# Attention stage: the low half of the turned rows behind the last division, the routing's scale ahead of the first

## The chip, the cores and the metric

The kernel runs on one core of a Trainium2 chip. The metric is the device time of one execution in microseconds (us), as the median of several runs.

## What is computed

The input is 16 batches of 256 tokens with 128 features. The reference is four residual layers: an attention over the heads of one token with a gated mixture of experts, then a causal attention with a routed mixture of experts:

```python
x = x + _L0_attn_ref(_layernorm(x, axis=-1), ...)
x = x + _L0_ffn_ref(_layernorm(x, axis=-1), ...)
x = x + _L1_attn_ref(_layernorm(x, axis=-1), ...)
x = x + _L1_ffn_ref(_layernorm(x, axis=-1), ...)
```

The change lies in the third layer and in the routing of the fourth. The third is causal self-attention with 16 heads of 64 features within each batch of 256 tokens:

```python
qkv = (x @ W_qkv + b_qkv).reshape(B, S, 3 * NUM_HEADS, HEAD_SIZE)
scores = jnp.einsum('bqhi,bkhi->bhqk', Q, K) / jnp.sqrt(jnp.float32(HEAD_SIZE))
probs = jax.nn.softmax(scores + mask, axis=-1)
vals = jnp.einsum('bkhi,bhqk->bqhi', V, probs)
return vals.reshape(B, S, NUM_HEADS * HEAD_SIZE) @ W_out + b_out
```

The fourth normalises the result, multiplies it by the router's weights (8 experts), takes the two best experts of each token and mixes their outputs by a softmax.

## The kernel before

The kernel has four stages, one behind the other with a barrier between them: statistics and preparation, the first layer, the causal attention (`stage_causal_attention`), and the mixture (`stage_mixture`). Each stage is a set of instruction lists, one for each engine, which run in the order in which they are written and meet only through semaphores (`wait_ge`, `then_inc`).

The causal attention works on one block of 256 tokens (one batch) at a time, on a pipeline of three blocks. `run` calls `step` for b from -1 to 15. In step b every engine goes over the 8 pairs of heads (u = 0 to 7) and does, for each pair, a piece of the attention of block b (flag `live`), a piece of the queries, keys and values of block b+1 (flag `prepare`), and between them pieces of the routing of block b-1 (flag `routed`, from b = 1 on). `more` says that there is a block b+2 (up to b = 13).

Matmuls in full precision are put together from high and low halves in a rounded format. The rows of a block are normalised, turned by TensorE into PSUM (`turn_x`, L1084, at the end of a step), copied by ScalarE as the high half (L1030), and VectorE takes the low half as the difference (`low_x`, L922). TensorE's first product of a step for the next block, `make_qk` for pair 0 (L1100), waits for this low half.

For the division of the softmax, TensorE makes the weighted values and the sums of the probabilities of a pair in one PSUM tile (`weigh_v`, L1164 and L1167), and VectorE divides (`divide`, L942 the reciprocal, L944 the product). The sums need the two halves of the probabilities added, which GpSimd does (`add_halves`, L1050), and `weigh_v` waits for it. VectorE also takes the row maxima of the next block's scores (`row_max`, L930 and L933).

The routing of block b-1 goes through step b as follows. In pair 0 VectorE adds the attention's output to the residual (L951) and takes the mean and variance (L687, L692); ScalarE makes the root (`roots`, L772, L775). VectorE makes the scale and shift from it (`scales`, L699 to L704, five instructions on 128x2). ScalarE writes the normalised rows of the two tiles, one at the end of pair 1 and one at the end of pair 2 (`normal_rows`, L782). The logits, the choice and the ranks follow in pairs 4 to 7. At the end of the step VectorE makes the gates (`weigh`, L740 to L746) and the positions of the rows (`positions`, L761 to L765), and GpSimd sends the rows to memory with four indirect DMAs (`scatter`, L843 and L846). GpSimd does that before its first `add_halves` of the next step, as its list says.

On ScalarE each pair begins with the exponential of block b's scores (L1002), then two rounded and two full copies of the queries and keys (L1009, L1013) and the copy of the values (L1016); L782 stands behind that copy, ahead of the next pair's exponential. On TensorE `make_v` of a pair (L1107) waits for the pair's first full copy (L1013).

Of the kernel before, what the change touches and what calls it, by code (L numbers as in the profile page):

```python
# [850 lines left out]
def stage_causal_attention(nc, x, mean, rstd, w, ident, ident_r, route, normalisation):  # L851

    with ExitStack() as ctx:
# [37 lines left out]
        with nc.Block() as block:  # L891
# [7 lines left out]
            def _(dve):  # L899
# [20 lines left out]
                def low_x(nb, j):  # L920
                    dve.wait_ge(s["x_hi_ready"], nb + 1)
                    nc.vector.tensor_tensor(x_lo[j][:], xT_ps, x_hi[j][:].bitcast(F32), ALU.subtract)\  # L922
                        .then_inc(s["x_ready"], 1)

                def row_max(nb, u):
                    dve.wait_ge(s["near_made"], PAIRS * nb + u + 1)
                    if u == 0:
                        dve.wait_ge(s["maxT_made"], nb)
                    dve.wait_ge(s["max_ready"], PAIRS * nb + u)
                    nc.vector.memset(held[:], 0.0)  # L930
                    for qt in range(TT):
                        for i in range(2):
                            last = nc.vector.tensor_tensor_reduce(  # L933
                                out=masked[:, i, qt, :], in0=near[:, i, qt, :], in1=w["mask_q"][:, qt, :], scale=-1.0, scalar=3.0e38,
                                op0=ALU.add, op1=ALU.min, accum_out=neg_max[:, qt, i, u:u + 1])
                    last.then_inc(s["max_ready"], 1)
# [15 lines left out]
                        .then_inc(s["x_done"], 1)  # L952

                def step(b, i, live, prepare, more, routed, first=False, half=0):
                    if prepare:
                        low_x(b + 1, 1 - i)
                    for u in range(PAIRS):
                        if routed and u == 0:
                            residual(b - 1)
                            route.statistics(dve, b - 1, s["x_done"])  # L960
                        if routed and u == 5:
                            route.take_logits(dve, b - 1, route_ps)
                        if prepare and u:
                            row_max(b + 1, u - 1)
                        if live and u:
                            divide(b, u - 1)
                        if routed and u == 1:
                            route.scales(dve, b - 1)
                        if routed and u == 5:
                            route.choose(dve, b - 1)  # L970
                        if routed and u == 6:
                            route.choose_more(dve, b - 1)
                        if more and u == PAIRS // 2:
                            normalised(b + 2)
                    if routed:
                        route.take_ranks(dve, b - 1, route_ps)
                    if prepare:
                        row_max(b + 1, PAIRS - 1)
                    if live:
                        divide(b, PAIRS - 1)  # L980
                    if routed:
                        route.weigh(dve, b - 1)
                        route.positions(dve, b - 1, 1 - i)
                    if live and not prepare:
                        residual(b)
# [3 lines left out]
                last.then_inc(s["xn_ready"], 1)  # L989
                dve.wait_ge(s["bias_made"], 1)  # L990
                nc.vector.tensor_tensor(w["bout"][:], w["bout"][:], y_ps[:, 0:D], ALU.add).then_inc(s["const_done"], 1)
                run(dve, step)

            @block.scalar
# [622 lines left out]
```

## Time and profile before

| what | value |
|---|---|
| median of 3 runs | 1441.49 us (1441.36 to 1445.21) |
| the profiled execution's own time | 1442.1 us |
| its span, first to last instruction | 1440.3 us |
| TensorE busy | 1177.1 us, 82% of the span |
| VectorE busy | 964.7 us, 67% |
| ScalarE busy | 728.8 us, 51% |
| GpSimd busy | 695.9 us, 48% |
| mean granted clock of TensorE | 0.928 of full speed |

The profile is of one execution. In its rows PE is TensorE (PEld its weight loads, which overlap its products), DVE is VectorE, ACT ScalarE and POOL GpSimd. A row of a timeline names the start, the length, the engine, the line of the kernel, the operation, and its output and input; a bracket at its end gives the idle time of the engine before it and what ended that. The attention stage lies between some 460 and 1208 us of the span, and the mixture stage follows. Instructions on one engine run in a pipeline, so the next may start somewhat before the one ahead has ended.

### The profile page before, as it was taken

To read this page: it belongs to the slowest core of one execution; us is meant where nothing else is said; L and a number is where in the kernel's file an instruction comes from. 1 tells how busy PE (TensorE), PEld (TensorE's weight loads), DVE (VectorE), ACT (ScalarE), POOL (GpSimd) and SP (SyncE) were. 2 spreads that over 40 slices of the span, in tenths; PEclk is the share of its full clock that TensorE was granted. 3 is DMA by queue.
4 is the path that set the end of the run, shared out by engine and by line. 5 is a ranking of instruction groups with operands and counts; after the bars stand their busy time and mean duration, and the time that the engine had idled before them with its cause. 6 is when DMAs were issued, how large, how long until landed. Compare 5 with 4: busy or idle time off the path is not lost. (4 is left out here: it accounts for less than half of the span.)

```text
span 1440.3 us, 26433 instructions
## 1 busy us (share of the span) xinstructions
PE 1177.1 (82%) x9574; PEld 961.2 (67%) x9574; DVE 964.7 (67%) x2726; ACT 728.8 (51%) x1534; POOL 695.9 (48%) x665
## 2 busy tenths in 40 slices
PE   0436999999981899999999999999999985499990
PEld 0115788888981677777777777777777763399990
DVE  1699988989417377777877778777787766322225
ACT  0224666666662456555565555655556532254440
POOL 0565545454102355565565655656556543155552
PEclk9857999999995599999999999999999998699995
DMA  9740000000000000000000000000000000355646
GB/s 332 297 181 1 1 0 0 0 0 1 1 1 0 0 2 1 9 8 9 1 9 9 9 8 2 8 9 8 9 1 9 9 9 8 123 202 195 209 150 190
DMA packets 48945, 72.91 MB, mean 51 GB/s; under 512 B 7341, under 2 KB 36224, under 8 KB 48192
## 3 DMA queue, kind: packets, MB, share of 16 engines
q1 hardware_dynamic: 43840, 61.16, 12.3%
q0 software_dynamic: 4992, 10.27, 2.1%
q8 instruction: 68, 1.11, 0.3%
q14 instruction: 45, 0.37, 0.1%
HBM read 22.24 MB, written 29.53 MB: 36 GB/s over the span
## 5 line engine op out<-in xcount | busy, mean ns | idle before, releaser
L942 DVE RECIPROCAL cau_recip<-cau_pv 128x256 f32<-128x256 f32 x128 | 224.8, 1756 | 107.0 <-PE cau_pv L1167 106.9
L1050 POOL TENSOR_TENSOR cau_both<-cau_probs 128x512 f32<-128x512 f32 x128 | 163.6, 1278 | 205.8 <-ACT cau_probs L1002 205.5
L1002 ACT ACTIVATE cau_probs<-cau_scores 128x1024 f32<-128x1024 f32 x128 | 130.8, 1022 | 149.7 <-PE cau_scores L1152 149.7
L933 DVE CUSTOM_DVE_ANT_0 cau_masked<-cau_near,all_w_c_mask_q 128x256 f32<-128x256 f32 x512 | 186.4, 420 | 24.4 <-issue 22.6
L1043 POOL TENSOR_TENSOR cau_qk_lo<-cau_qk_full,cau_qk_hi 128x256 fp32r<-128x256 f32 x256 | 182.7, 734 | 25.9 <-ACT cau_qk_full L1013 25.9
L551 PE MATMUL lat_mixed_ps<-w_b_w,lat_h 128*128 128x128 f32 x1024 | 139.4, 279 | 17.1 <-ACT lat_h L450 16.2
L1164 PE MATMUL cau_pv<-cau_probs,cau_v 128*64 128x256 f32 x1024 | 139.7, 394 | 4.4 <-POOL cau_both L1050 4.2
L551 PEld LDWEIGHTS lat_mixed_ps<-w_b_w,lat_h 128*128 128x128 f32 x1024 | 124.7, 191 | 25.7 <-ACT lat_h L450 25.7
L1009 ACT ACTIVATE cau_qk_hi<-cau_misc,all_w_c_bqk 128x256 fp32r<-128x256 f32 x256 | 121.4, 474 | 21.9 <-PE cau_misc L1102 21.9
L1389 POOL DMA_INDIRECT expert_rows<-top_y,top_dest x92 | 88.0, 957 | 89.4 <-DVE top_y L1321 68.1
L450 ACT ACTIVATE lat_h<-lat_h_ps,w_b_b 128x256 f32<-128x256 f32 x256 | 104.7, 475 | 46.5 <-PE lat_h_ps L543 45.2
L1013 ACT ACTIVATE cau_qk_full<-cau_misc,all_w_c_bqk 128x256 f32<-128x256 f32 x256 | 123.3, 482 | 0.1
L215 POOL TENSOR_TENSOR lat_weighted<-lat_scores,lat_v 128x2048 f32<-128x2048 f32 x16 | 72.3, 4519 | 86.1 <-ACT lat_scores L509 42.6
L221 POOL TENSOR_TENSOR lat_products<-lat_qk 128x2048 f32<-128x2048 f32 x16 | 74.7, 4666 | 74.2 <-DVE lat_weighted L215 56.9
L1100 PE MATMUL cau_misc<-cau_x_hi,cau_w_hi 128*128 128x256 f32 x256 | 77.4, 302 | 18.6 <-DVE cau_x_lo L922 18.1
L1321 DVE TENSOR_TENSOR top_y<-top_y_ps,top_wb 128x512 f32<-128x512 f32 x23 | 15.9, 692 | 112.5 <-PE top_y_ps L1426 112.5
L1164 PEld LDWEIGHTS cau_pv<-cau_probs,cau_v 128*64 128x64 f32 x1024 | 62.5, 137 | 41.0 <-POOL cau_both L1050 7.3
L1426 PEld LDWEIGHTS top_y_ps<-top_wb,top_h 128*128 128x128 f32 x736 | 85.6, 192 | 1.8
L1426 PE MATMUL top_y_ps<-top_wb,top_h 128*128 128x128 f32 x736 | 85.7, 275 | 0.0
L541 PE MATMUL lat_h_ps<-lat_x_hi,lat_w_hi 128*128 128x256 f32 x256 | 83.4, 326 | 0.0
L1141 PE MATMUL cau_scores<-cau_qk_hi 64*128 64x256 f32 x512 | 77.2, 297 | 0.8 <-ACT cau_probs L1002 0.8
L1167 PE MATMUL cau_pv<-cau_both,cau_ones 128*64 128x256 f32 x512 | 77.5, 381 | 0.0
(284 smaller groups left out, 3119.9 us busy)
## 6 DMA issues: line engine op xcount, KB each, us to landing
token_rows<-blank SPq DMA_DIRECT2D x26, 645.0 KB, 10.2
top_wa<-top_w SPq DMA_DIRECT2D x23, 512.0 KB, 3.9
top_wb<-all_w_d_wb SPq DMA_DIRECT2D x23, 322.0 KB, 2.5
top_rows<-token_rows SPq DMA_DIRECT2D x23, 258.0 KB, 3.1
top_back<-expert_rows SPq DMA_DIRECT2D x16, 256.0 KB, 5.1
all_w_d_wb<-in_d_wb SPq DMA_DIRECT2D x1, 2576.0 KB, 15.7
all_x<-in_x SPq DMA_DIRECT2D x4, 512.0 KB, 6.2
w_b_w<-in_b_w SPq DMA_DIRECT2D x2, 1024.0 KB
```

The lines of the kernel that those rows point to most:

```text
L450: last = nc.scalar.activation(h[:, e % 2, f, :], h_ps[:, e % 2, f, :], ACT.Gelu, bias=wf["b1"][:, at:at + 1])
L551: last = mm(mixed_ps[:, tile(t)], h[:, e % 2, f, tile(t)], wf["w2"][:, e * FT + f, :], start=False, stop=(e == E - 1 and f == FT - 1), ski ...
L933: last = nc.vector.tensor_tensor_reduce(out=masked[:, i, qt, :], in0=near[:, i, qt, :], in1=w["mask_q"][:, qt, :], scale=-1.0, scalar=3.0e ...
L942: nc.vector.reciprocal(recip[:], pv[u % 2][:, 1, :]).then_inc(s["recip_ready"], 1)
L1002: nc.scalar.activation(probs[:, u % 2], scores[:], ACT.Exp, scale=DH1 ** -0.5)\
L1009: nc.scalar.activation(qk_hi[:, f, :], misc[c][:, 0, :], ACT.Identity, bias=w["bqk"][:, f:f + 1]).then_inc(s["qk_hi_ready"], 1)
L1013: nc.scalar.activation(qk_full[:, c, :], misc[c][:, 0, :], ACT.Identity, bias=w["bqk"][:, f:f + 1]).then_inc(s["qk_full_ready"], 1)
L1043: nc.gpsimd.tensor_tensor(qk_lo[:, f, :], qk_full[:, c, :], qk_hi[:, f, :].bitcast(F32), ALU.subtract).then_inc(s["qk_lo_ready"], 1)
L1050: nc.gpsimd.tensor_tensor(both[:, u % 2], probs[:, u % 2, :, 0:T], probs[:, u % 2, :, T:2 * T], ALU.add)\
L1164: mm(pv[u % 2][rows(i), 0, :], v[i_v][:, kt, h * DH1:(h + 1) * DH1], probs[:, u % 2, i, kt * T:(kt + 1) * T], start=(kt == 0), stop=False, ...
L1389: nc.gpsimd.indirect_dma_start(out=ys, out_offset=bass.IndirectOffsetOnAxis(ap=dest[k % 4][:, t:t + 1], axis=0), in_=y[k % 2][:, t, :], in ...
L1426: last = mm(y_ps[:, k % 2, t, :], h[:, k % 2, f, t * P:(t + 1) * P], wb[k % 3][:, 0, f * D:(f + 1) * D], start=(f == 0), stop=(f == FT - 1))
```

## The change

Two calls move in VectorE's list of the attention stage. `low_x` for block b+2 is now the first thing behind the last division of step b; before, it was the first thing of step b+1, behind the gates and positions that end step b. `low_x` for block 0 stands ahead of the loop. And in pair 1 of a step `scales` stands ahead of the division of pair 0; before, it stood behind it. No instruction is added or dropped, and no buffer changes.

```diff
--- before.py
+++ after.py
@@ -952,8 +952,6 @@
                         .then_inc(s["x_done"], 1)
 
                 def step(b, i, live, prepare, more, routed, first=False, half=0):
-                    if prepare:
-                        low_x(b + 1, 1 - i)
                     for u in range(PAIRS):
                         if routed and u == 0:
                             residual(b - 1)
@@ -962,10 +960,10 @@
                             route.take_logits(dve, b - 1, route_ps)
                         if prepare and u:
                             row_max(b + 1, u - 1)
+                        if routed and u == 1:
+                            route.scales(dve, b - 1)
                         if live and u:
                             divide(b, u - 1)
-                        if routed and u == 1:
-                            route.scales(dve, b - 1)
                         if routed and u == 5:
                             route.choose(dve, b - 1)
                         if routed and u == 6:
@@ -978,6 +976,8 @@
                         row_max(b + 1, PAIRS - 1)
                     if live:
                         divide(b, PAIRS - 1)
+                    if more:
+                        low_x(b + 2, i)
                     if routed:
                         route.weigh(dve, b - 1)
                         route.positions(dve, b - 1, 1 - i)
@@ -989,6 +989,7 @@
                 last.then_inc(s["xn_ready"], 1)
                 dve.wait_ge(s["bias_made"], 1)
                 nc.vector.tensor_tensor(w["bout"][:], w["bout"][:], y_ps[:, 0:D], ALU.add).then_inc(s["const_done"], 1)
+                low_x(0, 0)
                 run(dve, step)
 
             @block.scalar
```

VectorE at the end of step 1 and the start of step 2, before: from the last division's product (L944) over the gates and positions of the routed block to the low half (`cau_x_lo`, L922).

```order
L944 TENSOR_TENSOR cau_headsT<-cau_pv,cau_recip 128x256
L740 TENSOR_TENSOR route_place<-route_choice,route_logits 128x16
L741 TENSOR_REDUCE route_other<-route_place 128x2
L742 TENSOR_SCALAR route_top<-route_other 128x2
L744 RECIPROCAL route_top<-route_top 128x2
L745 COPY route_gates<-route_top 128x2
L746 TENSOR_TENSOR route_gates<-route_other,route_top 128x2
L761 TENSOR_TENSOR route_picked<-route_choice,route_ranks 128x32
L763 TENSOR_REDUCE route_pos_f<-route_picked 128x4
L764 CAST route_pos<-route_pos_f 128x4
L765 MEMSET route_held 128x1
L922 TENSOR_TENSOR cau_x_lo<-cau_near,cau_x_hi 128x256
```

The same place with the change:

```order
L944 TENSOR_TENSOR cau_headsT<-cau_pv,cau_recip 128x256
L922 TENSOR_TENSOR cau_x_lo<-cau_near,cau_x_hi 128x256
L740 TENSOR_TENSOR route_place<-route_choice,route_logits 128x16
L741 TENSOR_REDUCE route_other<-route_place 128x2
L742 TENSOR_SCALAR route_top<-route_other 128x2
L744 RECIPROCAL route_top<-route_top 128x2
L745 COPY route_gates<-route_top 128x2
L746 TENSOR_TENSOR route_gates<-route_other,route_top 128x2
L761 TENSOR_TENSOR route_picked<-route_choice,route_ranks 128x32
L763 TENSOR_REDUCE route_pos_f<-route_picked 128x4
L764 CAST route_pos<-route_pos_f 128x4
L765 MEMSET route_held 128x1
```

The low half has moved ahead of ten instructions of the routing, and stands directly behind L944. It was behind them, and the residual (L951) was next.

VectorE in pair 1 of step 2, before: the first division (L942, L944), the scale's five instructions, and the first of the next row maxima (L930).

```order
L942 RECIPROCAL cau_recip<-cau_pv 128x256
L944 TENSOR_TENSOR cau_headsT<-cau_pv,cau_recip 128x256
L699 TENSOR_SCALAR route_half_var<-route_moments 128x2
L700 TENSOR_TENSOR route_square<-route_root 128x2
L701 TENSOR_TENSOR route_half_var<-route_square,route_half_var 128x2
L702 SCALAR_TENSOR_TENSOR route_scale<-route_half_var,route_root 128x2
L704 SCALAR_TENSOR_TENSOR route_shift<-route_moments,route_scale 128x2
L930 MEMSET cau_held 128x1
```

The same place with the change, from the last instruction of the row maxima of pair 0:

```order
L933 ISA cau_neg_max 128x1
L699 TENSOR_SCALAR route_half_var<-route_moments 128x2
L700 TENSOR_TENSOR route_square<-route_root 128x2
L701 TENSOR_TENSOR route_half_var<-route_square,route_half_var 128x2
L702 SCALAR_TENSOR_TENSOR route_scale<-route_half_var,route_root 128x2
L704 SCALAR_TENSOR_TENSOR route_shift<-route_moments,route_scale 128x2
L942 RECIPROCAL cau_recip<-cau_pv 128x256
L944 TENSOR_TENSOR cau_headsT<-cau_pv,cau_recip 128x256
```

The scale's five instructions now stand between the row maxima of pair 0 and the first division; they stood between that division and the row maxima of pair 1.

## Rows read from the trace of the kernel before

**Rows 1.** Waits, steps 6 to 13 (764 to 1125 us): total us, times, longest us.

```profile
PE cau_misc L1107 <- ACT cau_qk_full L1013: 10.5, 8, 1.3
...
PEld cau_pv L1164 <- POOL cau_both L1050: 1.8, 8, 0.2
```

**Rows 2.** Timeline of VectorE, step 5's end and step 6: start us, us, operation, [idle <-releaser].

```profile
761.91 0.42 DVE L944 TENSOR_TENSOR cau_headsT<-cau_pv,cau_recip 128x256 f32<-128x256 f32 x1
762.25 0.17 DVE L740 TENSOR_TENSOR route_place<-route_choice,route_logits 128x16 f32<-128x16 f32 x1
...
763.87 0.42 DVE L922 TENSOR_TENSOR cau_x_lo<-cau_near,cau_x_hi 128x256 fp32r<-128x256 f32 x1
...
771.97 1.76 DVE L942 RECIPROCAL cau_recip<-cau_pv 128x256 f32<-128x256 f32 x1 [2.18 <-PE cau_pv L1167]
...
774.10 0.55 DVE L699 TENSOR_SCALAR route_half_var<-route_moments 128x2 f32<-128x2 f32 x1
...
775.27 0.16 DVE L704 SCALAR_TENSOR_TENSOR route_shift<-route_moments,route_scale 128x2 f32<-128x2 f32 x1
```

**Rows 3.** Timeline of GpSimd, start of step 6.

```profile
763.89 0.19 POOL L843 TENSOR_TENSOR route_pool_held<-all_w_d_eps 128x1 f32<-128x1 f32 x1 [6.10 <-DVE route_pos L764]
...
769.06 1.29 POOL L1050 TENSOR_TENSOR cau_both<-cau_probs 128x512 f32<-128x512 f32 x1
```

**Rows 4.** Timeline of TensorE, step 6.

```profile
762.54 0.50 PE L1152 MATMUL cau_scores<-cau_mask_k,all_ident_r 128*128 128x256 f32 x2
...
764.35 0.39 PE L1100 MATMUL cau_misc<-cau_x_hi,cau_w_hi 128*128 128x256 f32 x1 [1.31 <-DVE cau_x_lo L922]
...
770.41 1.08 PE L1164 MATMUL cau_pv<-cau_probs,cau_v 128*64 128x256 f32 x8
...
773.79 0.50 PE L1152 MATMUL cau_scores<-cau_mask_k,all_ident_r 128*128 128x256 f32 x2
...
775.85 0.60 PE L1167 MATMUL cau_pv<-cau_both,cau_ones 128*64 128x256 f32 x4
...
777.76 0.39 PE L1107 MATMUL cau_misc<-cau_w_hi,cau_x_hi 128*128 128x256 f32 x1 [1.31 <-ACT cau_qk_full L1013]
...
786.58 0.60 PE L1167 MATMUL cau_pv<-cau_both,cau_ones 128*64 128x256 f32 x4
787.11 0.39 PE L1107 MATMUL cau_misc<-cau_w_hi,cau_x_hi 128*128 128x256 f32 x1
```

**Rows 5.** Timeline of ScalarE, step 6.

```profile
761.56 0.38 ACT L1030 CAST cau_x_hi<-cau_near 128x256 fp32r<-128x256 f32 x1
763.08 1.02 ACT L1002 ACTIVATE cau_probs<-cau_scores 128x1024 f32<-128x1024 f32 x1 [1.14 <-PE cau_scores L1152]
...
772.51 0.37 ACT L1016 COPY cau_v<-cau_misc 128x256 f32<-128x256 f32 x1 [0.24 <-PE cau_misc L1109]
775.47 0.60 ACT L782 ACTIVATE route_rows<-all_x,route_shift,route_scale 128x256 f32<-128x256 f32 x1 [2.59 <-DVE route_shift L704]
775.98 1.00 ACT L1002 ACTIVATE cau_probs<-cau_scores 128x1024 f32<-128x1024 f32 x1
```

**Rows 6.** Stretches: length, busy us of five engines (count), granted clock, DMA share, GB/s.

```profile
1176.00:1180.00 4.00, 3.62 (x20) 2.11 (x22) 0.74 (x1) 0.00 (x0) 1.82 (x4) 0.50 0.00 0
...
1250.00:1254.00 4.00, 2.37 (x15) 1.93 (x14) 1.28 (x3) 2.12 (x4) 0.00 (x0) 1.00 0.54 216
```

**Rows 7.** Timeline of TensorE, start of step 15; last row: mixture stage.

```profile
1176.38 1.98 PE L1164 MATMUL cau_pv<-cau_probs,cau_v 128*64 128x256 f32 x8 [4.02 <-POOL cau_both L1050]
...
1181.58 1.08 PE L1164 MATMUL cau_pv<-cau_probs,cau_v 128*64 128x256 f32 x8
...
1183.93 0.39 PE L1141 MATMUL cau_scores<-cau_qk_hi 64*128 64x256 f32 x2 [0.84 <-ACT cau_probs L1002]
...
1185.51 1.08 PE L1164 MATMUL cau_pv<-cau_probs,cau_v 128*64 128x256 f32 x8
...
1252.19 0.63 PE L1405 MATMUL top_xT_ps<-all_ident,top_rows 128*128 128x128 f32 x4 [1.63 <-DVE top_x_lo L1309]
```

## Prediction

> **What bounds the kernel now.** The chain of waits on the page starts from the last instruction and reaches back only into the mixture stage, so it says nothing of the attention stage that is changed. I therefore read attention from the timelines of its engines over one step in the middle (the end of step 5 and step 6), and the waits view over eight steps to see that these repeat. From L1164 at 770.41 in step 6 to the same product at 1176.38 in step 15 it is 405.97 us, so a step lasts 45.1 us [rows 4, 7]. TensorE is the engine nearest to being full, but what a step takes is set by a ring through all five engines, and the reader should follow it once round.
>
> It starts where TensorE weighs the values of the first pair (L1164 at 770.41) [rows 4]. That product frees VectorE's first division (L942 at 771.97, after 2.18 us idle); only behind the division come the five small instructions of the routing's scale, 774.10 to 775.43 [rows 2]. ScalarE has been free since its copy L1016 ended at 772.88, and stands for 2.59 us until the scale is there; its routed rows L782 then push the exponential of pair 2 to 775.98 [rows 5]. Behind that exponential comes the full copy for which TensorE waits 1.31 us (L1107 at 777.76) [rows 4]; this wait is there in each of the eight steps, 10.5 us in all [rows 1]. From there TensorE and then VectorE run on to the last division, which ends with L944 at 761.91 (one step earlier), the positions of the routed rows follow at once from 762.25 [rows 2], and their last instruction but one frees GpSimd at 763.89. GpSimd sends four scatters and only then adds the halves of the probabilities (L1050, 769.06 to 770.35) [rows 3]. TensorE starts L1164 at 770.41 [rows 4], some 0.06 us later: the ring is closed.
>
> A second wait looks as large: TensorE stands 1.31 us at L1100 (764.35) for the low half of the turned rows, which VectorE does at 763.87 behind the positions [rows 2, 4]. But that branch rejoins the ring at L1164, and there GpSimd ends last already: TensorE's weight load waits for L1050 in all eight steps, 0.2 us each [rows 1].
>
> **The change part by part.** No instruction is added or dropped; two groups move on VectorE. The other engines' orders and the DMA queues stay as they are.
>
> *Scale ahead of the first division.* The five instructions take 1.33 us (774.10 to 775.43) and move into the 2.18 us in which VectorE waits for the first product anyway [rows 2]. They need the root from ScalarE, which comes long before ScalarE's L1016 at 772.51, so they are done when ScalarE reaches the rows; L782 then runs at 772.9 and ends near 773.5. The exponential of pair 2 is next held by its scores: their last product starts at 773.79 [rows 4], and the like exponential at 763.08 came 0.54 us behind its product at 762.54 [rows 4, 5], so 774.33 in place of 775.98, which is 1.65 us earlier. L1107 came 1.78 us behind that exponential (777.76 − 775.98), so its copy is ready for 776.11. TensorE itself gets there at 775.85 + 0.53 = 776.38, where 0.53 is the distance from L1167 to L1107 without a wait (787.11 − 786.58) [rows 4]. So the wait goes whole and TensorE gains 777.76 − 776.38 = 1.38 us per step. Its bounds are the idle time alone, 1.31, and the exponential's gain, 1.65; I take 1.38, since TensorE's own order is the later of the two. What is late next is nothing near: divisions 2 and 3 still wait for TensorE. Steps 1 to 14 have this wait: 14 × 1.38 = 19.3 us. Step 15 prepares no further block, but there too an exponential is pushed back, and TensorE waits 0.84 us for it [rows 7]: 0.8 us more. Together 20.1 us earlier.
>
> *Low half directly behind the last division.* It reads the high half, which ScalarE ends at 761.94 [rows 5], and VectorE comes to it at 762.25, so it adds no wait. It does put one 128x256 instruction ahead of the positions. The instruction of the same shape ahead of it, L944, lets the next one start 0.34 us later (762.25 − 761.91) and lasts 0.42 [rows 2]: these are the two bounds, and I take 0.34, since nothing in the positions reads its result. The positions, the scatters, L1050 and L1164 all come 0.34 us later with respect to the last division. This happens where a step has both a routed block and a block after next, in steps 1 to 13: 13 × 0.34 = 4.4 us later (5.5 at 0.42).
>
> *TensorE's wait at L1100.* It goes: 1.31 us per step. I cost it at nothing, because what TensorE then has done earlier ends at L1164, which waits for GpSimd. TensorE will stand there 0.2 + 1.31 + 0.34, about 1.9 us, in place of 0.2. The residual and the statistics come earlier as well, and nothing waits for them.
>
> The new gap is longer than those of before. TensorE kept its full clock over an idle of 1.63 us in the mixture stage (L1405; granted 1.00), but after 4.02 us at the start of step 15 [rows 7] it was granted 0.50, which is 1.2 of 2.4 GHz [rows 6]. I go by the nearest row: 1.9 lies near 1.63, so the clock stays. The Trainium skill, "TensorE: Matmul & The Clock Gate", section "HAM oscillation — how this bites in real kernels", speaks against this part: a loop whose bursts of matmuls are parted by too long a wait loses the fast clock anew on every turn. By that rule, if this gap is too long, the time is that of the second rival; by the nearest row it is the sum below.
>
> **Sum.** −19.3 − 0.8 + 4.4 = −15.7 us. The profiled execution took 1442.1 us, 0.6 over the median of the three runs (1441.5), so the forecast is 1426.4 against it, and 1425.8 us as a median. With every bound at its worst (14 × 1.31 + 0.8 − 5.5) the gain is 13.6, at its best (14 × 1.65 + 0.8 − 4.4) it is 19.5: 1422.0 to 1427.9. The mixture stage follows behind a barrier and only shifts. The three runs differ by 3.9 us (1441.4 to 1445.2). A measurement can tell about 0.3% from no change, 4.3 us.
>
> **Rivals.**
> *The scale gains nothing, the low half costs.* If ScalarE's rows, freed of VectorE, were held by something else (the destinations that GpSimd writes, or the full copies behind GpSimd's late start), only the 4.4 us are left: 1445.9 us. For it: GpSimd's work shifts with L1164. Against it: the exponential has 2.59 us of plain idle before it, named to VectorE [rows 5]. It lies just at the border of same and slower.
>
> *The clock falls at the longer gap.* What it costs is seen in step 15: from L1164 to the next one 5.20 us (1176.38 to 1181.58) at the low clock, against 3.93 − 0.84 = 3.09 for the turn after it at the full one (1181.58 to 1185.51, less its wait) [rows 7]. That is 2.1 us each time, and 13 × 2.1 = 27.3 for 13 steps: 1453.1 us, slower. It decides from 8 of the 13 on (15.7 / 2.1 = 7.5). For it: one gap that did it, 4.02 us. Against: 1.63 us didn't.
>
> *Both waits add up.* If GpSimd were not last at L1164, TensorE would also keep the 1.31 at L1100, and the 0.34 would cost nothing: 1441.5 − 20.1 − 13 × 1.31 = 1404.4 us. For it: L1164 waited hardly at all so far. Against: 0.06 us between L1050's end and L1164's start means that GpSimd, whose start is tied to the positions, has no slack to give.
>
> **Chances.** Forecast, with its bounds, 0.87; both waits add up 0.03: faster by over 0.3% together 0.90. The clock falls 0.03: slower. The scale gains nothing 0.05, halved between within and slower; and 0.02 that the order on VectorE changes nothing that can be measured. So within 0.3% is 0.05 and slower 0.05, each rounded. The range takes the bounds, 1422.0 to 1427.9; below, it takes in that step 15 gets back the 2.1 us if its one long gap misses the clock's fall (1419.9 with the lower bound), and above, that a run lies as far over the median as the farthest of the three (3.7 us, 1431.6 with the upper bound): 1420.0 to 1431.5.
>
> **What would show it.** Per step: L782 some 2.6 us earlier with respect to L1164; no wait at L1107 for pair 2; L922 right behind L944 and no wait at L1100; GpSimd's L843 0.34 us later after the last division; TensorE waiting near 1.9 us for L1050, at a granted clock of 1.00; the step 45.1 − 1.38 + 0.34 = 44.0 us. I am wrong if L1107 still waits, if L1164 doesn't wait for L1050, or if the clock falls inside a step.

## The result, and the profile after

The change brings 1431.69 us as the median of five runs (1430.59 to 1436.62), against 1441.64 us (1441.36 to 1447.19) for the kernel before, run beside it: a ratio of 0.9918, 95% interval 0.9902 to 0.9934. That is 9.95 us faster where 15.7 were forecast: on the side that was named, and 0.2 us over the upper end of the range (1431.5). A second set of six runs of the same kernel gave 1433.8 us, 0.9937 [0.9921, 0.9953].

The profiled execution took 1436.6 us (span 1434.8). From the residual (L951) in step 1 to that in the drain behind step 15 it lasts 655.14 us, against 665.63 before: 10.5 us less, which agrees with the medians. The rest of its difference to the profile before lies ahead of the change: there the first residual stands at 547.11, against 541.95. In the kernels below the same place lies between 542.2 and 548.3, and no difference is built on it.

Lines from ScalarE's block on are one higher than before: L1165 is the L1164 of before, L1108 the L1107, L1051 the L1050. First the waits of TensorE from 765 to 1130 us (total us, times, longest us), which answer to [rows 1]. It is the only row: the two waits of 1.31 us a step are gone.

```profile
PE cau_pv L1165 <- POOL cau_both L1051: 17.0, 9, 1.9
```

VectorE at the end of step 5 and in step 6, which answers to [rows 2]:

```profile
764.92 0.42 DVE L944 TENSOR_TENSOR cau_headsT<-cau_pv,cau_recip 128x256 f32<-128x256 f32 x1
765.26 0.41 DVE L922 TENSOR_TENSOR cau_x_lo<-cau_near,cau_x_hi 128x256 fp32r<-128x256 f32 x1
765.60 0.17 DVE L740 TENSOR_TENSOR route_place<-route_choice,route_logits 128x16 f32<-128x16 f32 x1
...
768.66 0.42 DVE L951 TENSOR_TENSOR all_x<-cau_pv,all_x 128x256 f32<-128x256 f32 x1 [1.50 <-issue]
...
771.21 0.16 DVE L699 TENSOR_SCALAR route_half_var<-route_moments 128x2 f32<-128x2 f32 x1
771.40 0.20 DVE L700 TENSOR_TENSOR route_square<-route_root 128x2 f32<-128x2 f32 x1
771.64 0.16 DVE L701 TENSOR_TENSOR route_half_var<-route_square,route_half_var 128x2 f32<-128x2 f32 x1
771.83 1.89 DVE L702 SCALAR_TENSOR_TENSOR route_scale<-route_half_var,route_root 128x2 f32<-128x2 f32 x1
773.75 0.65 DVE L704 SCALAR_TENSOR_TENSOR route_shift<-route_moments,route_scale 128x2 f32<-128x2 f32 x1
775.28 1.76 DVE L942 RECIPROCAL cau_recip<-cau_pv 128x256 f32<-128x256 f32 x1 [0.88 <-PE cau_pv L1168]
```

The low half (L922) stands 0.34 us behind the last division's product, and the gates follow 0.34 us behind it, as forecast. The residual (L951) comes 3.74 us behind that product (764.92 to 768.66); before, it came 5.25 us behind it (L944 at 761.91, L951 at 767.16). The scale's five instructions start in VectorE's idle time, but they are done only at 774.40: L702 lasts 1.89 us and L704 0.65, where they took 0.16 each before. The first division's L942 then still has 0.88 us to wait for its product.

GpSimd at the same place, which answers to [rows 3]:

```profile
767.23 0.20 POOL L843 TENSOR_TENSOR route_pool_held<-all_w_d_eps 128x1 f32<-128x1 f32 x1 [6.42 <-DVE route_pos L764]
...
771.41 0.96 POOL L846 DMA_INDIRECT token_rows<-route_rows,route_pos  x1 [0.30 <-issue]
772.40 1.27 POOL L1051 TENSOR_TENSOR cau_both<-cau_probs 128x512 f32<-128x512 f32 x1
773.62 1.41 POOL L1044 TENSOR_TENSOR cau_qk_lo<-cau_qk_full,cau_qk_hi 128x256 fp32r<-128x256 f32 x2
```

Its first instruction after the positions comes 2.31 us behind L944 (764.92 to 767.23), 1.98 before: again 0.33 more. L702 on VectorE ends at 773.72, as GpSimd's addition L1051 does (772.40 + 1.27 = 773.67).

TensorE at the first weighing of steps 6 and 8, and the next one, which answers to [rows 4, 7]:

```profile
773.72 1.08 PE L1165 MATMUL cau_pv<-cau_probs,cau_v 128*64 128x256 f32 x8 [1.88 <-POOL cau_both L1051]
...
778.24 1.08 PE L1165 MATMUL cau_pv<-cau_probs,cau_v 128*64 128x256 f32 x8
...
861.78 1.97 PE L1165 MATMUL cau_pv<-cau_probs,cau_v 128*64 128x256 f32 x8 [1.89 <-POOL cau_both L1051]
...
867.85 1.08 PE L1165 MATMUL cau_pv<-cau_probs,cau_v 128*64 128x256 f32 x8
```

The gap of 1.9 us is there, named to GpSimd, and it is there in each of steps 3 to 14. The reader should compare the two pairs of rows: behind the same gap the next L1165 comes 4.52 us later in step 6 and 6.07 us later in step 8. The granted clock is the last but two of the columns of the stretches behind the two gaps, which answer to [rows 6]:

```profile
773.70:777.70 4.00, 3.98 (x40) 3.04 (x41) 3.05 (x6) 2.14 (x6) 4.00 (x7) 1.00 0.00 0
861.80:865.80 4.00, 4.00 (x23) 2.35 (x25) 1.79 (x2) 1.57 (x5) 4.00 (x7) 0.59 0.00 0
```

It is 1.00 in step 6 and 0.59 in step 8, where part of the 4 us ran at 1.2 GHz. Of the 13 gaps in steps 2 to 14, four have such a stretch (at 594.5, 684.05, 861.78 and 1083.47: 0.62, 0.57, 0.59, 0.57), nine have 1.00. The steps show it: of steps 2 to 13, the eight without a fall last 44.02 to 44.04 us from residual to residual, the four with one 45.71, 45.64, 45.56 and 45.66.

ScalarE goes from its copy to the routed rows without a wait, which answers to [rows 5], where it waited 2.59 us:

```profile
775.82 0.37 ACT L1017 COPY cau_v<-cau_misc 128x256 f32<-128x256 f32 x1 [0.23 <-PE cau_misc L1110]
776.09 0.60 ACT L782 ACTIVATE route_rows<-all_x,route_shift,route_scale 128x256 f32<-128x256 f32 x1
```

### The profile page after: what moved, and what is told of

The parts are those of the page before. It is cut to its first block and busy times, and to the rows that moved or that the text cites. A ratio compares the mean times of both kernels' runs of the same rounds, so it can differ in the third digit from the quotient of the medians.

```text
span 1434.8 us, 26420 instructions
## 1 busy us (share of the span) xinstructions
PE 1184.1 (83%) x9574; PEld 966.7 (67%) x9574; DVE 987.4 (69%) x2726; ACT 730.2 (51%) x1534; POOL 695.6 (48%) x665
## 5 line engine op out<-in xcount | busy, mean ns | idle before, releaser
L942 DVE RECIPROCAL cau_recip<-cau_pv 128x256 f32<-128x256 f32 x128 | 224.9, 1757 | 94.9 <-PE cau_pv L1168 94.8
L1051 POOL TENSOR_TENSOR cau_both<-cau_probs 128x512 f32<-128x512 f32 x128 | 163.2, 1275 | 194.7 <-ACT cau_probs L1003 194.4
L1165 PE MATMUL cau_pv<-cau_probs,cau_v 128*64 128x256 f32 x1024 | 142.8, 401 | 28.7 <-POOL cau_both L1051 28.7
L450 ACT ACTIVATE lat_h<-lat_h_ps,w_b_b 128x256 f32<-128x256 f32 x256 | 105.0, 476 | 46.4 <-PE lat_h_ps L543 45.1
L1010 ACT ACTIVATE cau_qk_hi<-cau_misc,all_w_c_bqk 128x256 fp32r<-128x256 f32 x256 | 121.7, 475 | 10.5 <-PE cau_misc L1103 10.5
L1165 PEld LDWEIGHTS cau_pv<-cau_probs,cau_v 128*64 128x64 f32 x1024 | 63.4, 139 | 66.4 <-POOL cau_both L1051 31.6
```

What stands on the lines that cost most here:

```text
L450: last = nc.scalar.activation(h[:, e % 2, f, :], h_ps[:, e % 2, f, :], ACT.Gelu, bias=wf["b1"][:, at:at + 1])
L942: nc.vector.reciprocal(recip[:], pv[u % 2][:, 1, :]).then_inc(s["recip_ready"], 1)
L1010: nc.scalar.activation(qk_hi[:, f, :], misc[c][:, 0, :], ACT.Identity, bias=w["bqk"][:, f:f + 1]).then_inc(s["qk_hi_ready"], 1)
L1051: nc.gpsimd.tensor_tensor(both[:, u % 2], probs[:, u % 2, :, 0:T], probs[:, u % 2, :, T:2 * T], ALU.add)\
L1165: mm(pv[u % 2][rows(i), 0, :], v[i_v][:, kt, h * DH1:(h + 1) * DH1], probs[:, u % 2, i, kt * T:(kt + 1) * T], start=(kt == 0), stop=False, ...
```

## Experiments

Each ratio stands against the kernel before, run on the same chip: 1444.68 us for the scale alone, the low half alone, the gap filled and the positions ahead, 1443.94 for the last two (the scatters with the order of before and with the scale alone), 1444.59 for the other four. A step is the time from one L951 to the next.

### The scale alone

The kernel before, with the scale's five instructions ahead of the division.

```diff
+                        if routed and u == 1:
+                            route.scales(dve, b - 1)
                         if live and u:
                             divide(b, u - 1)
-                        if routed and u == 1:
-                            route.scales(dve, b - 1)
```

> The kernel before with the scale's five instructions ahead of the first division, and the low half where it was. Theory (ring through GpSimd, and a clock that falls at some of the 1.9 us gaps): the step is 45.1 - 1.38 = 43.7 us, TensorE still waits 1.3 us at the first product of the next block and 0.2 us at the first weighing of values, the granted clock stays at 1.00 from step 2 to step 14, and the time is 1441.5 - 20.1 = 1421.4 us, some 10 us under the changed kernel. Rival A (both moves give a part of the 9.9 us): between the two kernels, over 1432. Rival B (TensorE has something else in the way, so the scale gives less than 1.38 per step also without any fall of the clock): the step is above 43.9 us at a clock of 1.00.

Measured: 1442.85 us, 0.9985 [0.9974, 0.9996]; a step 45.10 to 45.30 us. The forecast gain did not come. VectorE in step 6:

```profile
769.82 0.43 DVE L951 TENSOR_TENSOR all_x<-cau_pv,all_x 128x256 f32<-128x256 f32 x1 [2.85 <-PE cau_pv L1176]
...
772.38 0.74 DVE L699 TENSOR_SCALAR route_half_var<-route_moments 128x2 f32<-128x2 f32 x1
773.15 0.64 DVE L700 TENSOR_TENSOR route_square<-route_root 128x2 f32<-128x2 f32 x1
773.83 2.17 DVE L701 TENSOR_TENSOR route_half_var<-route_square,route_half_var 128x2 f32<-128x2 f32 x1
776.04 0.66 DVE L702 SCALAR_TENSOR_TENSOR route_scale<-route_half_var,route_root 128x2 f32<-128x2 f32 x1
776.73 0.61 DVE L704 SCALAR_TENSOR_TENSOR route_shift<-route_moments,route_scale 128x2 f32<-128x2 f32 x1
777.26 1.75 DVE L942 RECIPROCAL cau_recip<-cau_pv 128x256 f32<-128x256 f32 x1
```

GpSimd beside it:

```profile
766.57 0.19 POOL L843 TENSOR_TENSOR route_pool_held<-all_w_d_eps 128x1 f32<-128x1 f32 x1 [6.10 <-DVE route_pos L764]
...
771.75 1.29 POOL L1050 TENSOR_TENSOR cau_both<-cau_probs 128x512 f32<-128x512 f32 x1
773.00 1.41 POOL L1043 TENSOR_TENSOR cau_qk_lo<-cau_qk_full,cau_qk_hi 128x256 fp32r<-128x256 f32 x2
774.38 0.18 POOL L835 TENSOR_TENSOR route_pool_held<-all_w_d_eps 128x1 f32<-128x1 f32 x1
774.51 0.18 POOL L836 COPY route_rows<-all_w_d_dest 128x4 f32<-128x4 f32 x1
774.66 1.26 POOL L1050 TENSOR_TENSOR cau_both<-cau_probs 128x512 f32<-128x512 f32 x1
775.89 1.43 POOL L1043 TENSOR_TENSOR cau_qk_lo<-cau_qk_full,cau_qk_hi 128x256 fp32r<-128x256 f32 x2
```

The residual is 3.25 us behind GpSimd's L843 here (769.82 − 766.57); in the change it is 1.43 behind (768.66 − 767.23). So the scale begins 0.63 us after the first addition L1050, not 1.19 us before it, and its five instructions take 4.96 us (772.38 to 777.34) in place of 1.33. Two of them can be laid against GpSimd's rows, and end as it does: L699 at 773.12 (L1050 at 773.04), and L701 at 776.00, through everything up to the end of the second L1050 at 775.92. The division starts late at 777.26. TensorE's wait at L1107 falls from 1.31 us only to 0.53, and a new one of 0.71 comes at L1116, the product behind the row maxima: 1.24 us in place of 1.31. In its profile, what is left lies in steps 1 and 15 (43.65 and 35.04 us, where the kernel before has 44.64 and 36.70); there the five instructions take 0.94 and 0.95 us.

### The low half alone

The change, with the scale back behind the division.

```diff
-                        if routed and u == 1:
-                            route.scales(dve, b - 1)
                         if live and u:
                             divide(b, u - 1)
+                        if routed and u == 1:
+                            route.scales(dve, b - 1)
```

> The changed kernel with the scale's five instructions back behind the first division; only the low half is moved. Theory: the step is 45.1 + 0.34 = 45.4 us, TensorE doesn't wait at the first product but about 1.9 us at the first weighing, and the clock falls at some of these gaps, as with the whole change: 1441.5 + 4.4 = 1445.9 us without a fall, 1452 with four of 1.6 us each; slower than before in any case. Rival A (the 1.31 us at the first product is worth its length): 13 x 1.31 = 17 us faster, 1424.5.

Measured: 1452.13 us, 1.0052 [1.0036, 1.0067]: slower. Of steps 3 to 13 those without a fall last 45.42 to 45.44 us, which is 45.10 + 0.34; those with one last 45.51 to 46.36. The gap of 1.9 us at L1165 is there, and the granted clock behind it is 0.57 to 0.65 at 9 of 13. So the two parts don't add up: 1.8 us less and 7.4 us more alone (1444.68 − 1442.85, 1452.13 − 1444.68), 9.95 us less together.

### The gap filled

The change, with 14 unread products of 128x256 ahead of the first weighing; below the same with 7.

```diff
+                        if prepare and routed and u == 1:
+                            for n in range(14):
+                                mm(pv[1][:, 1, :], w_hi[:, 0:P], x_hi[1 - i][:], start=True, stop=True)
                         if live and u:
                             weigh_v(b, u - 1, i)
```

> The changed kernel with 14 products of 128x256 that nothing reads, written to the free second tile of the weighted values, which TensorE does while it would wait for the first weighing (steps 1 to 14). They should take 14 x 0.12 = 1.7 us of the 1.9 us gap. Theory (the shortfall is the clock's fall at the gap): no fall between steps 2 and 14, every step 44.0 us, 1431.7 - 4 x 1.6 = 1425.3 us although TensorE has more to do. Rival B (the shortfall is not the clock, for instance VectorE's two scale instructions that last 1.89 and 0.65 us beside GpSimd): 1431.7 or more, and the steps keep their unequal lengths.

Measured: 1429.55 us (1427.54 to 1435.48), 0.9903 [0.988, 0.9927]. The wait at L1165 in steps 2 to 14 is now 0.23 to 0.24 us (0.42 in step 2), the steps from the third on last 44.06 to 44.08 us, and the clock does not fall in them. The stretch from the residual of step 2 to that of step 15, columns as above:

```profile
586.16:1158.39 572.23, 568.92 (x5246) 449.81 (x5248) 477.43 (x1635) 329.76 (x723) 341.68 (x417) 1.00 0.03 8
```

So work in the gap takes the falls away, though it delays nothing that waited for GpSimd. The time is 4.2 us above what was expected. Of that 1.7 are explained: the same products also run in step 1, which has no gap to fill, and that step took 43.81 us in place of 42.13. The rest is no more than what the kernel before differs by: it took 1444.68 us beside this one, and 1441.64 beside the change, from whose time the expectation was worked out.

### The gap half filled

As above with `if prepare and b >= 2 and u == 1` and `range(7)`.

> The changed kernel with 7 products that nothing reads in the gap at the first weighing, from step 2 on: 7 x 0.12 = 0.8 us of its 1.9 us, so that 1.1 us of idle stay. Theory (the fall of the clock comes from a gap longer than those of before): gaps of 1.3 us never brought a fall, so none here between steps 2 and 14; every step from 2 on 44.0 us, and step 1 keeps its 42.1 us, which 14 products from step 1 on made 43.8: 1427 to 1428 us. Rival (any gap at this place brings the fall): one or more steps of 45.6 us remain.

Measured: 1427.01 us (1424.74 to 1429.8), 0.9881 [0.9864, 0.9899]. The gap is 1.06 us (1.23 in step 2), every step from the third on 44.02 to 44.04 us, the clock 1.00 from step 2 to step 15. The steps are as expected: this is the change without the falls, 17.6 us under the kernel before (1444.59 − 1427.01), where the forecast without falls was 15.7. The changed kernel on the same chip (below) took 6.8 us more (1433.8 − 1427.01); three falls of 1.64 us each are 4.9 of it, and the rest lies within the spread of the runs.

### The changed kernel again

> The changed kernel once more, on the same chip as the three before it. Theory: eight to ten steps of 44.03 us and three to six of 45.5 to 45.7, each of the longer ones with the granted clock at 0.5 to 0.7 behind the first weighing; not the same steps as in the first profile, since nothing in the kernel picks them. Rival (a certain step is longer for a reason of its own): the same four steps as before.

Measured: 1433.8 us (1433.12 to 1437.93), 0.9937 [0.9921, 0.9953]. The gaps are the same 1.89 to 1.90 us (2.08 in step 2), and the clock falls behind three: in steps 2, 7 and 12, where the first profile had it in 2, 4, 8 and 13. The three steps last 45.68, 45.64 and 45.65 us, the others 44.01 to 44.03. Which of the equal gaps brings the fall changes from one execution to the next.

### The positions ahead of the low half and the gates

The change, with the order behind the last division: positions, low half, gates, so that GpSimd starts sooner (in the mixture stage the positions stand ahead of the gates as well).

```diff
+                    if routed:
+                        route.positions(dve, b - 1, 1 - i)
                     if more:
                         low_x(b + 2, i)
                     if routed:
                         route.weigh(dve, b - 1)
-                        route.positions(dve, b - 1, 1 - i)
```

> The changed kernel with another order behind the last division: the positions first, then the low half, then the gates, which nothing in attention waits for. GpSimd is freed 0.34 + 0.95 = 1.29 us earlier than in the changed kernel (the six gate instructions, 762.25 to 763.20 before, leave its path), and the low half comes 0.67 us later than in the changed kernel. Theory: the step is 44.03 - 1.29 = 42.7 us, the gap at the first weighing shrinks to 0.2 to 0.4 us and one of about 0.4 us comes at the first product, no fall of the clock between steps 2 and 14: 1441.5 - 20.1 - 14 x 0.95 = 1408.1 us. Rival (GpSimd isn't what closes the ring): no more than the falls come back, 1425.

Measured: 1428.95 us, 0.9885 [0.9865, 0.9906]; a step 44.12 to 44.31 in place of the 42.7 expected. A miss, and of the same kind as the first: GpSimd's additions start sooner, so the scale stands beside them again. Its five instructions take 0.73, 0.65, 2.17, 0.66 and 0.60 us, and TensorE waits 0.53 us at the full copy and 0.72 at the row maxima. The gap at the weighing is gone (one wait of 0.2 us there from step 2 to step 14), and with it the falls. By its time alone this run would fit the rival too, that GpSimd doesn't close the ring; the experiment with the scatters, below, decides against that.

### The scale alone, with short subtractions on GpSimd

The first experiment, with GpSimd's low halves of the first pair cut to one column; the other columns are left out.

```diff
+                        w_lo_cols = 1 if (u == 0 and nb >= 2) else T
-                        nc.gpsimd.tensor_tensor(qk_lo[:, f, :], qk_full[:, c, :], qk_hi[:, f, :].bitcast(F32),
+                        nc.gpsimd.tensor_tensor(qk_lo[:, f, 0:w_lo_cols], qk_full[:, c, 0:w_lo_cols],
+                                                qk_hi[:, f, 0:w_lo_cols].bitcast(F32),
                                                 ALU.subtract).then_inc(s["qk_lo_ready"], 1)
```

> The kernel with only the scale moved, in which GpSimd, from step 2 on, subtracts one column instead of 256 for pair 0 of the next block, so the output of those blocks is wrong. There VectorE's five scale instructions took 4.9 us instead of 1.33 (772.38 to 777.26), while GpSimd ran its additions and subtractions from 771.75 to 777.3 without a pause. Theory C (VectorE's small instructions are stretched as long as GpSimd runs a tensor instruction, whatever VectorE itself waits for): with two of the three subtractions of that time gone, some 1.4 us, the scale takes under 3.5 us, L1116's wait of 0.7 us for the row maxima goes, and the step falls under 44.4 us from 45.1. Rival D (the five instructions wait for each other or for ScalarE, and GpSimd has nothing to do with it): they still take 4.9 us, the step stays at 45.1.

Measured: 1429.16 us, 0.9883 [0.9863, 0.9903]; of steps 3 to 13 five last 43.74 to 43.75 us and six 44.26 to 44.43. VectorE in step 6, one of the six:

```profile
765.68 0.42 DVE L951 TENSOR_TENSOR all_x<-cau_pv,all_x 128x256 f32<-128x256 f32 x1 [2.86 <-PE cau_pv L1178]
...
768.24 0.73 DVE L699 TENSOR_SCALAR route_half_var<-route_moments 128x2 f32<-128x2 f32 x1
769.00 0.16 DVE L700 TENSOR_TENSOR route_square<-route_root 128x2 f32<-128x2 f32 x1
769.19 0.18 DVE L701 TENSOR_TENSOR route_half_var<-route_square,route_half_var 128x2 f32<-128x2 f32 x1
769.41 2.72 DVE L702 SCALAR_TENSOR_TENSOR route_scale<-route_half_var,route_root 128x2 f32<-128x2 f32 x1
772.16 0.16 DVE L704 SCALAR_TENSOR_TENSOR route_shift<-route_moments,route_scale 128x2 f32<-128x2 f32 x1
```

The same instructions in step 4, one of the five:

```profile
681.37 1.33 DVE L702 SCALAR_TENSOR_TENSOR route_scale<-route_half_var,route_root 128x2 f32<-128x2 f32 x1
682.73 0.65 DVE L704 SCALAR_TENSOR_TENSOR route_shift<-route_moments,route_scale 128x2 f32<-128x2 f32 x1
```

VectorE's list is that of the first experiment to the letter. TensorE's wait of 1.30 us at the low half is as before, the one at the full copy is gone, and the six longer steps have 0.41 to 0.57 us at the row maxima. So the shorter steps fall by 1.36 us (45.10 − 43.74), which is what the scale was forecast to give.

What parts the two kinds of step is the scale itself. In step 6 L702 starts as GpSimd goes from the small subtractions to the next addition, and lasts until that addition and the subtractions of the next pair are over (772.13 against 772.10): the five take 4.08 us (768.24 to 772.32). In step 4 it lasts until the addition is over (682.70 against 682.68), and the five take 3.16 us (680.22 to 683.38). So it is in all eleven steps: 3.16 to 3.17 us and no wait at the row maxima in the five shorter ones, 3.94 to 4.10 us and the wait in the six longer ones. Under 3.5 was expected, and only the five have it. The cut also frees GpSimd 1.1 us earlier for the next pair, but it does so in all eleven, so it is not what makes the difference between them. What picks the steps was not tried.

### GpSimd's scatters behind its first additions

The change, with the four indirect DMAs of a block sent behind the first addition and subtractions of the next step, so that these no longer queue behind them.

```diff
+                        if b >= 2 and u == 0:
+                            route.scatter(pool, b - 2, i)
                         if routed and u == 0:
                             route.destinations(pool, b - 1, 1 - i, first, half)
-                    if routed:
+                    if routed and not prepare:
                         route.scatter(pool, b - 1, 1 - i)
```

> The changed kernel, with GpSimd's four scatters moved from the end of a step behind the first addition and subtractions of the next step. Theory (the changed kernel's ring closes through the positions and the scatters, and TensorE's 1.9 us at the first weighing is what it leaves free): the first weighing waits for GpSimd no more, the scale finds GpSimd at its scatters, and the step is 44.03 - 1.9 + about 0.2 = 42.3 us, with no fall of the clock between steps 2 and 14: 1431.7 - 13 x 1.7 - 4 x 1.6 = 1403 us, in a range of 1398 to 1412. Rival (VectorE's last divisions bind as soon as TensorE is let go, or the scatters hold up the second addition as they did the first): the wait moves to the second weighing, and the step stays above 43.5 us.

Measured: 1403.88 us (1403.1 to 1406.72), 0.9728 [0.9713, 0.9743]: faster than both kernels. GpSimd at the start of a step:

```profile
753.42 1.27 POOL L1051 TENSOR_TENSOR cau_both<-cau_probs 128x512 f32<-128x512 f32 x1 [6.39 <-ACT cau_probs L1003]
...
756.03 0.19 POOL L843 TENSOR_TENSOR route_pool_held<-all_w_d_eps 128x1 f32<-128x1 f32 x1
756.37 1.01 POOL L846 DMA_INDIRECT token_rows<-route_rows,route_pos  x1
```

VectorE beside it:

```profile
754.88 0.42 DVE L951 TENSOR_TENSOR all_x<-cau_pv,all_x 128x256 f32<-128x256 f32 x1 [1.49 <-issue]
...
757.42 0.17 DVE L699 TENSOR_SCALAR route_half_var<-route_moments 128x2 f32<-128x2 f32 x1
...
758.21 0.16 DVE L704 SCALAR_TENSOR_TENSOR route_shift<-route_moments,route_scale 128x2 f32<-128x2 f32 x1
759.55 1.76 DVE L942 RECIPROCAL cau_recip<-cau_pv 128x256 f32<-128x256 f32 x1 [1.17 <-PE cau_pv L1170]
```

The first addition is done before TensorE comes to its weighing. The scale runs beside the indirect DMAs and takes 0.95 us in all (757.42 to 758.37), 0.16 to 0.17 for each instruction. From step 3 to step 13 a step lasts 42.36 to 42.38 us; what is left of TensorE's waits in it is 0.23 us at the second pair's weighing.

### The same scatters with the order of before, and with the scale alone

The edit of the last experiment, on the kernel before and on the kernel with the scale alone.

> The kernel before, with GpSimd's scatters of a block moved behind the first additions of the step after, and VectorE's order untouched. Theory (three separate waits in a row: L1164 on GpSimd, L1100 on the low half, L1107 on the scale's rows): only the 0.2 us at L1164 goes, the 1.31 us at L1100 and at L1107 stay: a step of 44.9 us, and some 3 us off the kernel before, about 1441 against a kernel before of 1444. Rival (the scatters were what held the step, and VectorE's order is worth nothing once they are out of the way): a step near 42.4 us as in the kernel with both, about 1404.

Measured: 1456.37 us, 1.0093 [1.0066, 1.012]: slower, where some 3 us less were expected. The scale, behind the division as before, now stands beside the subtractions of the second pair on GpSimd (685.03 to 686.44):

```profile
685.01 0.16 DVE L699 TENSOR_SCALAR route_half_var<-route_moments 128x2 f32<-128x2 f32 x1
685.20 0.61 DVE L700 TENSOR_TENSOR route_square<-route_root 128x2 f32<-128x2 f32 x1
685.85 0.62 DVE L701 TENSOR_TENSOR route_half_var<-route_square,route_half_var 128x2 f32<-128x2 f32 x1
686.50 0.16 DVE L702 SCALAR_TENSOR_TENSOR route_scale<-route_half_var,route_root 128x2 f32<-128x2 f32 x1
686.70 0.16 DVE L704 SCALAR_TENSOR_TENSOR route_shift<-route_moments,route_scale 128x2 f32<-128x2 f32 x1
```

It takes 1.85 us in place of 1.33, and TensorE's wait at the full copy is 1.83 us in place of 1.31:

```profile
689.18 0.38 PE L1109 MATMUL cau_misc<-cau_w_hi,cau_x_hi 128*128 128x256 f32 x1 [1.83 <-ACT cau_qk_full L1013]
```

The step is 45.53 to 45.72 us where the clock stays. Behind 7 of the 13 gaps of 1.83 to 2.00 us the granted clock is 0.58 to 0.72, and up to step 13 a step with such a fall lasts 46.93 to 46.96. Behind the 1.30 us at the low half, in the same steps, it is 1.00 each time.

> The kernel before, with the scale ahead of the first division and GpSimd's scatters behind the first additions, the low half left behind the positions. Theory (GpSimd's additions stretch the scale, its indirect DMAs do not): the scale's five instructions stand beside the indirect DMAs, take about 0.16 us each and end before the first product does; the wait at L1107 goes and the 1.31 us at L1100 stay: a step of 43.5 us, 1419 to 1423 against a kernel before of 1444. Rival (the scale needs the earlier residual that only the low half's move brings): the scale is late and stretched as in the run with the scale alone, the step near 44.9, about 1441.

Measured: 1420.77 us, 0.9839 [0.9819, 0.986]; a step 43.64 to 43.75 us. The scale's five instructions have means of 0.16 to 0.22 us, the wait at the full copy is gone, the 1.30 us at the low half stay, and no clock falls. The theory holds here, and its rival falls: with GpSimd's additions out of the way the scale doesn't need the earlier residual. Against the kernel with the whole change and the scatters behind the additions, the low half's move then gives 43.65 − 42.37 = 1.28 us per step, which is TensorE's wait of 1.30 us with nothing taken off. In all it is 16.9 us (1420.77 − 1403.88), between runs on two chips on which the kernel before differs by 0.65.

## Why the prediction was right, and where it missed

**The ring and the step.** Right where the clock stays. With the change a step lasts 44.03 us, where 44.0 were forecast, the wait at L1108 for the second pair is gone, L922 costs 0.34 us on the way to GpSimd, ScalarE's rows come 2.69 us earlier with respect to the weighing (2.37 behind it, 5.06 before; some 2.6 were forecast), and TensorE stands 1.9 us for GpSimd.

**The clock.** This is the term that was mis-sized, from the step "I go by the nearest row: 1.9 lies near 1.63, so the clock stays". It was costed at nothing; the four longer steps are 45.71 + 45.64 + 45.56 + 45.66 − 4 × 44.03 = 6.5 us over the others. With them the −15.7 become −9.2, and −9.95 were measured; without them the profiled attention gained 10.5 + 6.5 = 17.0, of which 0.9 over the forecast lie in step 15 (1.7 us, where 0.8 were forecast). That the gap is what does it is shown by the two kernels that fill it: no fall, 1427.01 us with half of it filled. The nearest row was one idle of 1.63 us in another stage, and one row can't show what holds at some of the gaps alone. The rival on the clock had the mechanism, but neither the size nor the count: 1.5 to 1.7 us each in place of 2.1, as the price was taken from the longer gap of step 15, and 3 or 4 of 13 where all 13 were priced. That the change came out faster is in part luck: with the low half alone the same gap brought 9 falls of 13, and 9 of 1.6 us would have left 1.3 of the 15.7. By the rule of the Trainium skill, "TensorE: Matmul & The Clock Gate", section "HAM oscillation — how this bites in real kernels", the clock is lost anew on each turn of a loop whose wait is too long; here that holds for 4 of 13 equal gaps, and the measurement decides.

**The scale.** Its gain came, but two sentences of the working were wrong. "The five instructions take 1.33 us" and fit into the idle time: they took 3.19 (771.21 to 774.40), and fit because the same change makes more room for them: the residual, and with it the scale, comes 1.51 us sooner behind the last division (3.74 us behind it, 5.25 before), and the first division 0.30 later (10.36 behind it, 10.06 before). A sign of it stood in the trace of the kernel before, in [rows 2]: L699 there takes 0.55 us, from 774.10 to 774.65, where each of the other four takes 0.16, and GpSimd's subtractions beside it end at 774.62:

```profile
773.20 1.42 POOL L1043 TENSOR_TENSOR cau_qk_lo<-cau_qk_full,cau_qk_hi 128x256 fp32r<-128x256 f32 x2
```

The second sentence is "The residual and the statistics come earlier as well, and nothing waits for them": the scale does. Its start ahead of GpSimd's addition is what leaves it under the time of VectorE's idle; without the low half's move it comes beside the additions, takes 4.96 us, and gains nothing. So the wait at L1100, costed at nothing for TensorE, was worth the whole term of the scale in steps 2 to 13.

**The low half.** Right in size, as its run alone shows (45.42 to 45.44 us where the clock stays). That alone it makes the kernel slower follows from the forecast's own terms.

**The rivals.** That the scale gains nothing did not happen in the change, and happens without the low half, through VectorE and not through ScalarE, where the prediction had put it. That both waits add up did not happen either, for the reason given: GpSimd was last at L1164. With its scatters out of the way it is no longer, and the step is 42.37 us, where that rival's terms give 45.1 − 1.38 − 1.31 = 42.41. That the time, 1403.88 us, is as near to its 1404.4 is in part luck, as the kernel before took 1444.59 beside it, 3.1 more than the sum starts from.

## What to carry to other kernels

Where two edits meet at one rendezvous of engines, work out each alone as well as both: here one was worth 1.8 us, the other cost 7.4, and together they gained 9.95. Look for what queues ahead of the engine that ends last, and move that: GpSimd's four indirect DMAs stood ahead of the one addition that TensorE waited for, and sending them behind it was worth 30 us on top of the change (1433.8 − 1403.88, side by side). A price for a small instruction is good only for the neighbours that it had in the trace.

## What the hardware showed that was not expected

**VectorE's small instructions beside GpSimd.** An instruction on 128x2 that takes 0.16 us beside GpSimd's indirect DMAs (the scatters behind the first additions) took 0.52 to 3.44 us beside its additions and subtractions. In the twelve traces 306 of the scale's instructions lasted 0.5 us or more, and each of them ended 0.02 to 0.09 us behind the end of an addition or subtraction of GpSimd (776.00 and 775.92, 773.72 and 773.67, 772.13 and 772.10 in the rows above). The five together took 0.95 us (scatters behind the additions), 1.33 (before), 1.85, 3.19, 4.08 and 4.96 us.

The Trainium skill, "SBUF — State Buffer", section "SBUF: two separate sides", says that VectorE and GpSimd share a pair of ports under an exclusive lock, which the one that comes first holds for its whole instruction while the other stands, and that VectorE's instructions with two inputs in SBUF are among those that need it, against a GpSimd instruction that reads SBUF. The trace of the scale alone agrees for L704, which starts beside a subtraction and ends with it (777.34 and 777.32). L701 there is held longer than one instruction: it starts at 773.83 beside a subtraction that ends at 774.41, and stands to the end of the addition behind it (776.00 and 775.92). In the change L702 starts at 771.83, beside the last indirect DMA and 0.57 us before the addition's start in the profile, and is held all the same. So are, in step 15, one instruction with the positions ahead (3.44 us) and one with the scatters alone (2.10 us). GpSimd's spans in the profile are rough, so which came first there stays open.

**The clock at equal gaps.** Idle times of TensorE of 1.29 to 1.41 us inside a step were never followed by a lower clock: 26 in steps 2 to 14 of the kernel before, each with 1.00 in the 4 us behind it. Those of 1.83 to 2.08 us were followed by one at 4 and 3 of 13 in the two profiles of the change, at 9 with the low half alone, and at 7 with the scatters alone. The longest idle of each of the twelve traces' attention steps, 2.72 to 4.02 us at the start of step 15, was followed by one every time (0.50 to 0.67 in the 4 us behind it). What decides which of the equal gaps it is was not tried.
